# A decoder layer on eight cores: weight quantization without GpSimd comparisons, a new order of the steps, and held loads

### Which function is being tuned?

```python
# x, ctx: (64, 64, 256); 16 retention heads of 16; 32 query heads and 8 key groups of 8
x = layernorm(x + retention(x))     # Q K^T * decay, times V; per-head norm; silu gate; W_O
x = layernorm(x + cross(x, ctx))    # grouped softmax attention over 64 context tokens; Wfc, bfc
def absmean_quant(w):
    scale = mean(abs(w))
    return sign(w) * (abs(w) >= 0.7 * scale)
h = gelu(x @ absmean_quant(w1).T + b1)            # w1: (1024, 256)
x = layernorm(x + h @ absmean_quant(w2).T + b2)   # w2: (256, 1024)
```

### What was edited?

The quantized weight becomes Sign(w), written by ScalarE, times (|w| >= threshold), by VectorE in two halves per weight; GpSimd compares nothing. ScalarE replaces w by |w| in place while it sums. Each weight has its own mean and threshold. The load of the second weight and those behind it wait for the second block's retention scores. The order of steps changes on all engines; context keys and values and one of the means go to other PSUM banks. Epsilon additions of some norms go from GpSimd to VectorE, two low parts of the hidden layer from VectorE to GpSimd, and one inverse from ScalarE (Ln, Exp) to VectorE (reciprocal).

The banks:

```diff
+        mean_bank = [big[:, 3, 0, 0:1], row_bank[:, 0, 0:1]]
+        key_bank = [banks[0][0], big[:, 1, :, :]]
```

The loads:

```diff
-            load(w2_raw.rearrange("p (k n) -> p k n", k=FC), w2.rearrange(chunks, p=P), "w2_in")
             load(ident[:, :], c_ident, "ident_in")
...
             load(pick[:, :, :].rearrange("p a b -> p (a b)"), c_pick, "pick_in")
+            eng.wait_ge(S["r"], 2)
+            load(w2_raw.rearrange("p (k n) -> p k n", k=FC), w2.rearrange(chunks, p=P), "w2_in")
             load(ones[:, :, :].rearrange("p a b -> p (a b)"), c_ones, "ones_in")
```

TensorE:

```diff
             def variances(n):
...
-                done(eng, "gp", n)
+                if n == 0:
+                    done(eng, "kx_sb", 0)
+                else:
+                    done(eng, "vx_sb", 0)
...
-            ret_values(0)
+            ret_values(0, 0)
+            ret_values(0, 1)
+            ctx_keys(0)
             ret_scores(1)
+            ctx_values()
+            ret_values(1, 0)
             variances(0)
-            ret_values(1)
-            ctx_keys(0)
+            ret_values(1, 1)
+            ctx_keys(1)
+            weight_means(0)
             variances(1)
-            ctx_keys(1)
-            ctx_values()
-            weight_means()
             ret_out(0)
             value_spread()
+            ret_out(1)
             x1_transposes(0)
-            ret_out(1)
             cross_queries(0)
             cross_scores(0, 0)
-            x1_transposes(1)
             shift_transposes(0, 0, 0)
             shift_transposes(0, 0, 1)
-            cross_queries(1)
+            x1_transposes(1)
             cross_scores(0, 1)
             shift_transposes(0, 0, 2)
             shift_transposes(0, 0, 3)
+            cross_queries(1)
             prob_values(0, 0)
             shift_transposes(0, 1, 0)
             shift_transposes(0, 1, 1)
+            weight_means(1)
             cross_scores(1, 0)
```

ScalarE:

```diff
+            def weight_signs(k):
+                raw, o = ((w1_raw, w1q), (w2_raw, w2q))[k]
                 landed(eng, ("w1_in", "w2_in")[k])
-                eng.activation(o[:, :, :].rearrange("p a b -> p (a b)"), raw, ACT.Abs, accum_out=abs_sum[:, k:k + 1])\
-                   .then_inc(S["w_abs"], 1)
+                eng.activation(o[:, :, :].rearrange("p a b -> p (a b)"), raw, ACT.Sign).then_inc(S["w_sign"], 1)
+
+            def weight_sizes(k):
+                raw = (w1_raw, w2_raw)[k]
+                eng.wait_ge(S["w_sign"], k + 1)
+                eng.activation(raw, raw, ACT.Abs, accum_out=abs_sum[:, k:k + 1]).then_inc(S["w_abs"], 1)
...
-            weight_sizes(0)
             input_high("cT", 0)
             input_high("cT", 1)
-            weight_sizes(1)
+            weight_signs(0)
             squares(0)
             eng.preload_act_table_set("natural_log_exp_and_others")
+            cross_keys(0)
+            cross_values()
+            weight_sizes(0)
             head_logs(0)
             head_rstd(0)
             squares(1)
-            cross_keys(0)
+            cross_keys(1)
             head_logs(1)
             head_rstd(1)
-            cross_keys(1)
-            cross_values()
+            cross_values_spread()
             norm_rstd(0, 1)
             high_part("x1T", 0)
-            cross_values_spread()
             cross_queries(0)
             norm_rstd(1, 1)
-            high_part("x1T", 1)
+            weight_signs(1)
             exponent(0, 0, 0)
             exponent(0, 0, 1)
-            cross_queries(1)
+            high_part("x1T", 1)
             exponent(0, 0, 2)
             exponent(0, 0, 3)
+            weight_sizes(1)
+            cross_queries(1)
             weight_logs(0, 0)
             weight_inverses(0, 0)
...
-            weight_logs(1, 1)
-            weight_inverses(1, 1)
             eng.preload_act_table_set("gelu_and_others")
```

VectorE:

```diff
+            def ternary(k, half):
...
+                eng.scalar_tensor_tensor(out=o[:, part], in0=raw[:, part], scalar=thr[:, k:k + 1], in1=o[:, part],
+                                         op0=ALU.is_ge, op1=ALU.mult).then_inc(S[f"w_quant{k + 1}"], 1)
+
+            def last_inverse():
+                tile_done(eng, "pv", 1, 1)
+                eng.reciprocal(oT[1][:, 1, :, :], mix_bank[:, 1, :].rearrange("p (c s) -> p c s", c=KC))\
+                   .then_inc(S["rd"], 1)
...
-            ternary(0)
             norm_apply(1, 1, 0)
             norm_apply(1, 1, 1)
...
+            softmax_shift(0, 0, 1)
             low_part("x1T", 1)
-            softmax_shift(0, 0, 1)
+            ternary(0, 0)
...
             softmax_shift(0, 1, 1)
+            ternary(0, 1)
             normalize(0, 0)
+            thresholds(1)
...
-            ternary(1)
+            ternary(1, 0)
+            ternary(1, 1)
+            last_inverse()
             normalize(1, 1)
...
-            gelu_low(0)
+            norm_eps(1, 2)
+            gelu_low(2)
             norm_apply(1, 2, 0)
             norm_apply(1, 2, 1)
-            gelu_low(1)
-            gelu_low(2)
             gelu_low(3)
```

GpSimd:

```diff
-                eng.tensor_scalar(r, bn2[:, n, k - 1, :, 1], EPS, None, ALU.add).then_inc(S[f"ep{k}"], 1)
...
-            at_least(0)
             plus_bias(0, 1)
             plus_bias(1, 1)
-            at_least(1)
+            gelu_low(0)
+            gelu_low(1)
             norm_rstd(1, 2)
```

More of the change, by code:

```diff
@@ L134, in build @@
         thr = sb("thr", [P, 2])
-        below = sb("below", [P, 2])
         attn_eps = sb("attn_eps", [P, 1])
@@ L191, in build @@
         turn_bank, mix_bank, row_bank = banks[0], banks[1][1], banks[1][0]
+        mean_bank = [big[:, 3, 0, 0:1], row_bank[:, 0, 0:1]]
+        key_bank = [banks[0][0], big[:, 1, :, :]]
         names = """ident_in x0_in x1_in xT0_in xT1_in qw_in kw_in xpos_in small_in v_in g_in decay_in c0_in c1_in mean_in xq_in
             kv_in pick_in wo_in gn_in ones_in wfc_in b1_in w1_in w2_in bias_in centre_in x_store
-            w_hi w_lo w_glo w_late w_zero x_zero w_gn w_abs w_abs_all w_thr w_top w_quant1 w_quant2 vc wv_hi wv_lo
+            w_hi w_lo w_glo w_late w_zero x_zero w_gn w_abs w_abs_all w_thr w_sign w_quant1 w_quant2 vc wv_hi wv_lo
             xTh xTl q k q_swap k_swap q_terms k_terms q_rot k_rot q_par g th gp v v_par r rm av sqd yg gate_wd gate_bd
@@ L199, in build @@
             xs xm xd xt xp pv ln rd od o2 a2 st2 ag2 ep2 po2 x2d x2b x2T x2Th x2Tl
-            f h hh hs hh1 hs1 fo a3 st3 ag3 ep3 po3 y3d""".split()
+            f h hh hs hs_late hh1 hs1 fo a3 st3 ag3 ep3 po3 y3d""".split()
         S = {n: sem(n) for n in names}
@@ L346, in ret_scores, with ret_values @@
                 mm.then_inc(S["r"], 1)
-            def ret_values(n):
+            def ret_values(n, t):
                 done(eng, "v_par", n)
[L351 to L363, removed]
+                tile_done(eng, "rm", n, t)
+                for c in range(KC):
+                    for b in range(2):
+                        for par in range(2):
+                            for r in range(4):
+                                at = (2 * c + par) * SEQ
+                                mm = eng.matmul(
+                                    banks[n][1][32 * r:32 * r + 32, c, t * P + b * SEQ:t * P + (b + 1) * SEQ],
+                                    v_par[n][:, par, b, t, c * P + 32 * r:c * P + 32 * r + 32],
+                                    rT[n][:, r, t, at:at + SEQ], start=(par == 0), stop=(par == 1),
+                                    tile_position=(0, 32 * r))
+                if t == TP - 1:
+                    mm.then_inc(S["av"], 1)
             def variances(n):
@@ L374, in ctx_keys @@
                 done(eng, "cTl", n)
-                tile_done(eng, "rm", 1, 1)
+                if n == 0:
+                    done(eng, "gp", 0)
+                else:
+                    tile_done(eng, "rm", 1, 1)
                 eng.wait_ge(S["w_late"], 2)
-                project(WXK, cT_hi[n], cT_lo[n], big[:, n, :, :], "kx_ps")
+                project(WXK, cT_hi[n], cT_lo[n], key_bank[n], "kx_ps")
             def ctx_values():
                 landed(eng, "kv_in")
-                tile_done(eng, "rm", 1, 1)
+                done(eng, "gp", 1)
                 for n in range(NB):
@@ L387, in ctx_values, with weight_means @@
                         at = (n * TP + t) * XG * XD
-                        mm = split_product(big[:, 2, 0, at:at + XG * XD],
+                        mm = split_product(row_bank[:, 0, at:at + XG * XD],
                                            [(cT_in[n][:, kc, toks], kv_raw[:, 1, kc, :]) for kc in range(KC)])
                 mm.then_inc(S["vx_ps"], 1)
-            def weight_means():
+            def weight_means(k):
                 eng.wait_ge(S["w_zero"], 1)
-                eng.wait_ge(S["w_abs"], 2)
-                tile_done(eng, "rm", 1, 1)
-                eng.matmul(big[:, 3, 0, 0:2], all_mean[:, :], abs_sum[:, :], start=True, stop=True)\
+                eng.wait_ge(S["w_abs"], k + 1)
+                if k == 0:
```

(64 more changed lines are left out.)

### Where does the old version spend its time?

The page is one execution under the profiler, slowest core; times in us unless marked ns, Lnnn a source line. Parts: engine busy times, 40 slices in busy tenths (PEclk is TensorE's granted clock), DMA queues, the critical chain, the costliest instruction groups (busy, mean ns, idle before and its releaser), DMA issues.

```text
span 123.6 us, 3097 instructions; the slowest of 8 cores (119.7 to 123.6 us)
## 1 busy us (share of the span) xinstructions
PE 90.5 (73%) x1314; PEld 78.3 (63%) x1314; DVE 80.7 (65%) x126; ACT 55.9 (45%) x106; POOL 44.3 (36%) x42
## 2 busy tenths in 40 slices
PE   0089999962999970694399797997699823999910
PEld 0089997861498940682296666686699613999910
DVE  4857799643742089469970969699580169377681
ACT  4342259899226960353131353535433991119100
POOL 8401623999500099600998000000000059100431
PEclk9999999998559999689756999999779995599997
DMA  2997999970000000000000000000000000000022
GB/s 58 238 307 244 286 363 281 267 194 14 5 0 5 3 3 0 0 0 5 0 0 0 5 0 5 0 5 0 0 5 0 0 0 5 0 0 0 0 85 85
DMA packets 7324, 7.63 MB, mean 62 GB/s; under 512 B 1680, under 2 KB 6416, under 8 KB 7312
## 3 DMA queue, kind: packets, MB, share of 16 engines
q1 hardware_dynamic: 7040, 7.19, 19.5%
q10 hardware_dynamic: 272, 0.26, 0.9%
HBM read 6.92 MB, written 0.52 MB: 60 GB/s over the span
## 4 chain that ended last, share of the span: by engine, by line
PE 56%; DVE 23%; issue 9%; DMA 4%; ACT 3%; POOL 2%; POOLq 1%; DVEq 0%; ACTq 0%
PE pair L288 7%; PE big L288 7%; PE pair L413 6%; PE big L275 6%; PE pair L358 5%; PE pair L531 4%; DMA heads_a<-in_wqk 4%; DVE heads_a L961 4%; DVE e_max L950 4%; PE pair L460 4%; PE big L444 3%; PE pair L270 3%; PE pair L275 3%; PE big L342 2%; DVE bn L931 2%
## 5 line engine op out<-in xcount | busy, mean ns | idle before, releaser
L1131 POOL TENSOR_SCALAR rstd<-bn 128x2 f32<-128x2 f32 x2 | 1.2, 606 | 42.9 <-DVE bn L935 42.9
L950 DVE TENSOR_REDUCE e_max<-big 128x16 f32<-128x1024 f32 x8 | 9.7, 1216 | 5.8 <-PE big L444 5.8
L531 PE MATMUL pair<-w2q,w_lo 128*128 128x256 f32 x32 | 9.9, 334 | 4.7 <-DVE w_lo L986 4.7
L724 ACT ACTIVATE heads_b<-pair 128x512 f32<-128x512 f32 x16 | 8.8, 591 | 7.4 <-PE pair L460 7.4
L460 PE MATMUL pair<-ident,heads_a 128*128 128x128 f32 x64 | 10.4, 315 | 2.0 <-issue 2.0
L460 PEld LDWEIGHTS pair<-ident,heads_a 128*128 128x128 f32 x64 | 8.4, 163 | 4.2 <-issue 4.2
L1170 POOL TENSOR_SCALAR w1q<-w_raw,thr 128x2048 fp32r<-128x2048 f32 x1 | 7.2, 7171 | 10.5 <-DVE below L972 10.5
L531 PEld LDWEIGHTS pair<-w2q,w_lo 128*128 128x128 f32 x32 | 7.3, 227 | 5.6 <-issue 2.8
L961 DVE TENSOR_TENSOR heads_a<-big,e_max 128x1024 f32<-128x1024 f32 x8 | 9.8, 1223 | 0.2
L531 PE MATMUL pair<-w2q,w_hi 128*128 128x256 f32 x32 | 9.2, 314 | 0.0
L606 ACT ACTIVATE T_hi<-pair 128x512 fp32r<-128x512 f32 x4 | 2.4, 597 | 14.4 <-PE pair L270 14.4
(11 more groups left out here) (144 smaller groups left out, 262.4 us busy)
## 6 DMA issues: line engine op xcount, KB each, us to landing
w_raw<-in_w SPq DMA_DIRECT2D x2, 1024.0 KB, 12.5
xT_in<-in_xt SPq DMA_DIRECT2D x2, 256.0 KB, 5.2
decay<-in_c_decay SPq DMA_DIRECT2D x1, 512.0 KB, 8.8
cT_in<-in_ct SPq DMA_DIRECT2D x2, 256.0 KB, 8.1
x_in<-in_x SPq DMA_DIRECT2D x2, 256.0 KB, 9.7
out<-x_b SPq DMA_DIRECT2D x4, 128.0 KB, 1.7
heads_a<-in_wqk ACTq DMA_DIRECT2D x1, 256.0 KB, 5.1
heads_a<-in_wqk SPq DMA_DIRECT2D x1, 256.0 KB, 6.5
```

Source lines behind the costliest of these rows:

```text
L531: mm = eng.matmul(banks[n][t][:, 0, :], a[:, fc, t * P:(t + 1) * P], w2q[:, fc, :], start=(fc == 0 and a is h_lo), stop=(fc == FC - 1 and ...
L724: eng.activation(pT[i % 2][:, r, :, :, :].rearrange("p a b c -> p (a b c)"), turn_bank[r % 2].rearrange("p a b -> p (a b)"), ACT.Exp, scal ...
L950: eng.tensor_reduce(e_max[n][:, heads], score_rows(half), AX.X, ALU.max).then_inc(S["xm"], 1)
```

### How fast was the old version?

| what | value |
|---|---|
| measured time, median of 3 (range) | 125.21 us (125.04 to 126.6) |
| profiled execution, its own time | 125.51 us |
| its span, slowest core | 123.6 us (cores 119.7 to 123.6) |
| TensorE matmul busy | 90.5 us (73%) |
| VectorE busy | 80.7 us (65%) |
| ScalarE busy | 55.9 us (45%) |
| GpSimd busy | 44.3 us (36%) |
| chain that ended last | TensorE 56%, VectorE 23%, issue 9%, DMA 4%, ScalarE 3%, GpSimd 2% |

### What was predicted before the run?

No single engine was taken to bound the kernel, but hand-overs between TensorE, VectorE, ScalarE and GpSimd. Savings of 12.5 us less 2.5 given back left 10, so 115.2 us, range 110.5 to 119.5.

### Faster or slower?

Faster: a run takes 10.7% less time than it did.

The changed kernel takes 111.44 us (median of 4, 111.11 to 112.01), the kernel before 125.12 us beside it: ratio 0.893, 95% interval 0.886 to 0.900.

What follows compares the result with a forecast made beforehand.

Steps and rivals of the forecast that it cites:

- the pause: First half, TensorE: an unexplained pause of 2.17 us while loads still run; 1.0 us counted as saved by the held loads.
- GpSimd's comparison beside VectorE: GpSimd's 7.17 us comparison beside VectorE's product, 2.46 us instead of 0.69; without the comparison 1.8 us come back.
- The moves of projection and queries: Second block: output projection moved into time in which VectorE normalizes, 2.0 us saved; cross queries moved, 1.5 us saved.
- the comparison cut into halves: First weight's comparison on VectorE, 2.04 us, cut into halves that fit where VectorE waits for scores; 2.0 us saved.
- The late part: Late in the kernel: TensorE's two waits for the hidden layer's low parts shrink, 3.5 us; epsilon additions leave GpSimd, 0.7.
- the epsilon additions: Epsilon additions leave GpSimd, where a pair takes 0.58 us; worth 0.7 us in all.
- The price of Sign: ScalarE: two added Sign passes, each about 1.90 us, plus TensorE's new waits on ScalarE's copies; 2.5 us given back.

### Why was the prediction right, and where its terms were off?

The forecast was 115.2 us, clearly faster; 111.4 us was measured. Direction and range were right. The list of causes was right too, but the largest was priced at less than a fifth of its size, and the clock had no term at all.

- **The main cause: the second weight's load no longer runs while TensorE needs its next instructions.** The prediction gave the pause 1.0 us. With that load put back into its old place, so that no load was held, and all else changed, the kernel took 117.0 us instead of 111.4: 5.6 of the 13.7 us. The pauses (1.06 and 2.36 us on the slowest core) came back, 1.9 to 3.6 us in all on each of the eight cores, and the granted clock after them was 0.76 instead of 1.00 on the slowest one. Each long pause ends 2.2 to 3.0 us after a packet on the queue that carries instructions. This is the step that failed, by size: the pause was called unexplained and counted by less than half, and neither the pause ahead of it (1.09 us in the kernel before) nor the clock behind it was read (0.60 from 31 to 38 us, where a step of 128 small matmuls took 3.88 us, against 1.99 us for the same number at full clock in the kernel after).
- **The hold paid in the new order and not in the old one.** The hold is the wait of that load, and of those behind it, for the second block's retention scores. Put into the kernel before by itself, with the steps that need the late weight moved back, it made the time 131.5 us, 5.9 us slower. Some 3 us of that are a pause of 5.28 us (4.2 to 6.7 over the cores) one block of instructions later, and its clock; another 3.3 us are a GpSimd comparison that the moved steps put beside VectorE's work. In the changed kernel a packet of instructions comes at 28 us, just as the loads are issued, the loads' packets pass between it and the next at 34 us, and TensorE does not stop. There twelve large matmuls (the first context keys) lie between the small ones, so a block lasts longer: 3.7 us with the load put back (25.20 to 28.86), where it lasted 2.3 us before (25.65 to 27.91). A part of the pauses does not need the load: with the hold put alone into the kernel before, TensorE paused 0.6 to 1.6 us just ahead of the held loads, while no load moved. The Trainium skill, Runtime: NRT & Kernel Launch, section Instruction fetch mechanics, says that instructions are refilled in blocks of 16 KiB, 256 instructions, over a DMA queue of the sequencer's own, and calls the cost mostly hidden. The blocks agree: pauses 126 or 127 matmuls apart, each with its weight load, and packets of 0.02 MB on the instruction queue. That it is mostly hidden does not agree for the kernel before, where 1.8 to 3.0 us of it showed on every core. That the packet waits behind the loads' packets is inferred from where the packets lie; when it was asked for is not in the trace.
- **GpSimd's comparison beside VectorE.** The 1.8 us for it were right for the row itself: put back beside the product, it made 2.54 us of 0.68. But the kernel took 116.0 us, 4.6 more, as TensorE idled 3.67 us behind that product and then, on the slowest core, had 1.2 GHz for ten microseconds. In the kernel before the comparison cost more than the product: the normalization behind it took 1.86 us instead of 0.73, and with the quantization alone changed the second output projection came 5.5 us after the first on most cores, instead of 8.8. The Trainium skill, SBUF — State Buffer, section SBUF: two separate sides, has VectorE and GpSimd share a port pair that one of them locks for its whole instruction while the other fully blocks, and counts a VectorE instruction with two SBUF inputs among those that need it. The trace agrees in part. An instruction with two SBUF operands that met the comparison was held the longer the earlier it started: an addition took 4.96 us when it started 0.6 us into the comparison, products 2.54 and 2.46 us when they started 2.5 and 2.7 us into it. But each ended 1.7 to 2.0 us ahead of the comparison's recorded end (GpSimd's recorded spans are rough), and the addition behind the two held products, also of two SBUF operands, kept its 0.69 us. The softmax steps, which read PSUM, kept 1.22 us.
- **The moves of projection and queries** were counted at 3.5 us and are worth 2.4: with the old order of them the kernel took 113.8 us. The gain of the second scores, 12.8 us, shrinks to 10.7 by the third: between the two the chain is TensorE's alone, with the queries (2.17 us) in it now, and the second scores and the transposes behind them at the lower clock (2.02 and 1.90 us; later ones take 1.12 and 1.02). The 2.0 us for the comparison cut into halves were not tried by themselves; the chain after holds neither half.
- **The late part** was counted at 4.2 us (3.5 and 0.7). Alone in the kernel before it gave 2.5: 122.4 us. The wait of 4.7 us for the low parts went, but the second block's norm starts no earlier (its first addition 2.0 us after the start of the projection instead of 1.9), and the epsilon additions gave almost nothing: the addition and the power took 0.58 and 0.73 us on GpSimd, and now 0.17 on VectorE and 1.03 on GpSimd.
- **The price of Sign** was right in kind. Quantization alone, in the old order, gained 2.0 us (123.0 us) with the squares held up 3.8 us. In the changed kernel one pass over a weight, the first Sign, stands ahead of the squares where two did before; they start at 26.55 us instead of 29.12, and the loss is gone.

The parts are not additive: 5.6, 4.6, 2.4 and 2.5 make 15.1 us, more than the 13.7 measured. The first two both contain a loss of clock, but whether that is why the sum is too large was not tried. What the order of the retention and context steps is worth by itself was not tried; it can't be read from the sum.

### What carries over to other kernels?

A gap of TensorE that no semaphore explains, at the same instruction on every core, is to be counted in instructions: if such gaps lie a fixed number apart, ask which loads move just then, and whether long or short instructions fill the block. A load can be held until the next block has landed, but where it is released decides the sign: the same hold was worth 5.6 us in one order, and in another, one block's packet came 5 us into the loads and the pause cost about 3 us. And a stall of TensorE is to be priced with the matmuls that follow it at 1.2 GHz: pauses of 3.4 us made the kernel 5.6 us slower, and 1.86 us more in one VectorE product made it some 4 us slower. Last, a step moved only to make an experiment possible can cost as much as what is tested: time the stretches one by one, as between the two output projections here.

### What was not expected of the hardware?

- The same power over 128x2 elements took GpSimd 0.73 us with an addition of its own just ahead of it, and 1.03 us after a wait for VectorE. Why was not tried.
- VectorE's reciprocal of 128x256 from PSUM took 1.76 us, where a product of that size takes 0.42.
- Beside a GpSimd comparison of 7.61 us, one VectorE addition of 128x512 took 4.96 us in the kernel with the hold alone, twice the 2.46 us of the product in the kernel before. The addition started 0.6 us into the comparison and the product 2.7 us; they ended 5.6 and 5.1 us after its start. So in these cases the price of meeting a comparison looks like a time to wait for, not a factor.
- With no load moving, TensorE still paused 0.6 to 1.6 us behind a run of small matmuls (the kernel before with the load held back, at 25 to 28 us).
